# Between the SAGE layers of a graph kernel: products for the gathers first, residual products from a kept h

### What does this kernel compute?

```python
def _sage_layer(x, src, dst, Wl_i, bl_i, Wr_i):
    msg = x[src]
    agg = jax.ops.segment_sum(msg, dst, num_segments=N_NODES)
    cnt = jax.ops.segment_sum(jnp.ones((src.shape[0],), x.dtype), dst, num_segments=N_NODES)
    mean = agg / jnp.clip(cnt, 1.0)[:, None]
    return mean @ Wl_i + bl_i + x @ Wr_i
...
h = x
for i in range(N_LAYERS):
    h = _sage_layer(h, src, dst, Wl[i], bl[i], Wr[i])
    if i < N_LAYERS - 1:
        h = jax.nn.relu(h)
...
x = _layernorm(x + sage(x))      # then
x = _layernorm(x + cgconv(x, edge_attr))
```

### Which lines change?

Between the layers TensorE makes only `h @ Wl`, and the transposes of the next chunk are issued ahead of it. Relu writes every chunk to a region of its own, `h_all`, in the part of `pq` ahead of `res`. The residual products are made from `h_all` after all products for y, and ScalarE copies them to `res` behind the next layer's first indices. `hr` becomes two buffers; `acc` is cleared by one memset behind the last chunk instead of in seven pieces; the loops over chunks are unrolled. The rows for the later conversion of indices (`d_rows` and the like) move from `pq` to `work`, and that conversion waits for the residual products.

```diff
+        h_two = [work[:, k * 896:(k + 1) * 896].rearrange("p (u f) -> p u f", f=F) for k in range(2)]
+        h_all = pq[:, 0:NW * F].rearrange("p (w f) -> p w f", f=F)
...
-        d_rows = part(NC * P, i32)
...
+        d_rows = work[:, 3584:4480].bitcast(i32)
...
             # SyncE
             sp.wait_ge(s["ea_sorted"], 32)
+            sp.wait_ge(s["res_kept"], 4 * NCH)
...
             # TensorE
             def conv_columns():
                 pe.wait_ge(s["rowsf"], 1)
+                pe.wait_ge(s["res_kept"], NCH * 2)
...
-                with pe.Fori(0, NCH) as it:
+
+                def transposes(it):
                     c = layer * NCH + it
                     for k, wins in enumerate(QUADS):
                         pe.wait_ge(s["h_ready"], c * CW + wins[-1] + 1)
-                        pe.wait_ge(s["h_copied"], c * 2 + 1)
+                        pe.wait_ge(s["h_copied"], max(1, c * 2 + k))
                         for u in wins:
-                            last = te.transpose(ps_tr[:, u, :], hr[:, u, :], ident[:, :])
+                            last = te.transpose(ps_tr[:, u, :], h_two[it % 2][:, u, :], ident[:, :])
                         last.then_inc(s["h_transposed"], 1)
-                    for b, wins in enumerate(PAIRS):
-                        pe.wait_ge(s["h_copied"], c * 2 + b // 2 + 1 + 1)
-
-                        pe.wait_ge(s["prod_dve"] if b % 2 else s["prod_act"], (c + NCH) * 2 + 1)
+
+                def y_products(it):
+                    c = layer * NCH + it
+                    for k, wins in enumerate(QUADS):
+                        pe.wait_ge(s["h_copied"], c * 2 + k + 1 + 1)
+                        if it >= 2:
+                            pe.wait_ge(s["prod_dve"] if k else s["prod_act"], (NCH + c - 1) * 2 + 1)
                         for u in wins:
-                            last = te.matmul(ps_prod[:, u, :], lhsT=hT[:, u, :], rhs=w0_sb[:, layer + 1, :],
+                            last = te.matmul(ps_first(it % 2)[:, u, :], lhsT=h_all[:, it * CW + u, :], rhs=w0_sb[:, layer + 1, 0:F],
                                              start=True, stop=True)
                         last.then_inc(s["products"], 1)
+
+                def res_products(it):
+                    for k, wins in enumerate(QUADS):
+                        if it:
+                            pe.wait_ge(s["res_kept"], (layer * NCH + it - 1) * 2 + k + 1)
+                        for u in wins:
+                            last = te.matmul(ps_tr[:, u, :], lhsT=h_all[:, it * CW + u, :], rhs=w0_sb[:, layer + 1, F:2 * F],
+                                             start=True, stop=True)
+                        last.then_inc(s["res_ready"], 1)
+
+                transposes(0)
+                for it in range(NCH):
+                    if it + 1 < NCH:
+                        transposes(it + 1)
+                    y_products(it)
+                for it in range(NCH):
+                    res_products(it)
...
             # ScalarE
-                with act.Fori(0, NCH) as it:
-                    c = it + layer * NCH
-                    act.wait_ge(s["products"], (c + NCH) * 4 + 1)
+
+                def relu(it):
+                    c = layer * NCH + it
                     for k, wins in enumerate(QUADS):
                         act.wait_ge(s["h_transposed"], c * 2 + k + 1 + 1)
-                        alone(act)
-                        sc.activation(hT[:, wins[0]:wins[-1] + 1, :], ps_tr[:, wins[0]:wins[-1] + 1, :], ACT.Relu,
-                                      bias=blT_sb[:, layer:layer + 1]).then_inc(s["h_copied"], 1)
+                        sc.activation(h_all[:, it * CW + wins[0]:it * CW + wins[-1] + 1, :], ps_tr[:, wins[0]:wins[-1] + 1, :],
+                                      ACT.Relu, bias=blT_sb[:, layer:layer + 1]).then_inc(s["h_copied"], 1)
+
+                relu(0)
+                for it in range(NCH):
+                    c = layer * NCH + it
+                    if it + 1 < NCH:
+                        relu(it + 1)
                     act.wait_ge(s["y_free"], c + NCH)
-                    for b in (0, 2):
-                        act.wait_ge(s["products"], (c + NCH) * 4 + b + 1 + 1)
-                        w, n = PAIRS[b][0], len(PAIRS[b])
-                        sc.copy(y_staged(it % 2, w, n), ps_prod[:, w:w + n, 0:F])
-                        sc.copy(res[:, bass.ds(it * (CW * F) + w * F, n * F)].rearrange("p (u f) -> p u f", f=F),
-                                ps_prod[:, w:w + n, F:2 * F]).then_inc(s["prod_act"], 1)
+                    act.wait_ge(s["products"], c * 2 + 1)
+                    sc.copy(y_staged(it % 2, 0, 4), ps_first(it % 2)[:, 0:4, :]).then_inc(s["prod_act"], 2)
                 first_indices()
+                for it in range(NCH):
+                    for k, wins in enumerate(QUADS):
+                        act.wait_ge(s["res_ready"], (layer * NCH + it) * 2 + k + 1)
+                        sc.copy(chunk(res, it, F)[:, wins[0]:wins[-1] + 1, :], ps_tr[:, wins[0]:wins[-1] + 1, :])\
+                            .then_inc(s["res_kept"], 1)
...
             # VectorE
                 def new_h(it):
 
                     c = layer * NCH + it
-                    dve.wait_ge(s["h_transposed"], c * 2 + 1)
+                    dve.wait_ge(s["h_transposed"], max(1, c * 2 - 1))
                     for u in range(CW):
                         w = it * CW + u
                         v.scalar_tensor_tensor(
-                            out=hr[:, u, :], in0=acc[:, bass.ds(w * FA, F)], scalar=inv[:, bass.ds(w, 1)],
-                            in1=res[:, bass.ds(w * F, F)], op0=ALU.mult, op1=ALU.add).then_inc(s["h_ready"], 1)
-                    dve.wait_ge(s["h_ready"], (c + 1) * CW)
-                    v.tensor_copy(acc[:, bass.ds(it * (CW * FA), CW * FA)], zero[:, :].to_broadcast([P, CW * FA]))\
-                        .then_inc(s["acc_clear"], 1)
-
-                def copy_products(it):
+                            out=h_two[it % 2][:, u, :], in0=acc[:, w * FA:w * FA + F], scalar=inv[:, w:w + 1],
+                            in1=res[:, w * F:(w + 1) * F], op0=ALU.mult, op1=ALU.add).then_inc(s["h_ready"], 1)
+
+                def copy_y(it):
...
+                    dve.wait_ge(s["products"], c * 2 + 2)
+                    v.tensor_copy(y_staged(it % 2, 4, 3), ps_first(it % 2)[:, 4:7, :]).then_inc(s["prod_dve"], 2)
 
                 new_h(0)
-                with dve.Fori(1, NCH) as it:
-                    new_h(it)
-                    copy_products(it - 1)
-                copy_products(NCH - 1)
+                new_h(1)
+                for it in range(NCH):
+                    copy_y(it)
+                    if it + 2 < NCH:
+                        new_h(it + 2)
+                dve.wait_ge(s["h_ready"], (layer + 1) * NW)
+                v.memset(acc[:, :], 0.0).then_inc(s["acc_clear"], NCH)
```

More of the change, by code:

```diff
@@ L168, in build_gnn @@
         d_win = work[:, 5376:5376 + NT // 2].bitcast(bf16)
-        d_rows = part(NC * P, i32)
[L170 to L173, removed]
+        d_rows = work[:, 3584:4480].bitcast(i32)
+        s_rows = work[:, 4480:5376].bitcast(i32)
+        d_rowsf = work[:, 5376:6272]
+        s_rowsf = work[:, 8320:9216]
+        assert at[0] <= r_off and NC * P == 896
         ea_part = [pq[:, 2 * EA_C + k * EA_C // 2:2 * EA_C + (k + 1) * EA_C // 2].bitcast(bf16) for k in range(3)]
@@ L235, in build_gnn @@
             fl f_counted f_onehot f_rank f_pos f_scattered f_done
-            idx_ready landed onehots added_items summed iota_put h_ready h_transposed h_copied
+            idx_ready landed onehots added_items summed iota_put h_ready h_transposed h_copied res_ready res_kept
             prod_act prod_dve var_z rs_z coef_z x1_ready x1_tr x1_copied x1_prod p_done q_staged q_written x_kept acc_clear
@@ L276, in _ @@
         def _(sp):
-            for name, slots in (("products", NCH * 4 + 1), ("added_items", OHS), ("p_done", 4), ("q_free", 2), ("q_staged", 2), ("pre_ready", GB),
+            for name, slots in (("added_items", OHS), ("p_done", 4), ("q_free", 2), ("q_staged", 2), ("pre_ready", GB),
                                 ("added", GB), ("oh_copied", 2), ("agg", GB), ("agg_added", 2 * G)):
@@ L1208, in _ @@
                 dve.wait_ge(s["prod_dve"], (layer + 1) * (NCH * 2) + 1)
+                if layer:
+                    dve.wait_ge(s["res_kept"], layer * NCH * 2)
                 alone(dve)
@@ L1216, in new_h @@
                         v.scalar_tensor_tensor(
-                            out=hr[:, u, :], in0=acc[:, bass.ds(w * FA, F)], scalar=inv[:, bass.ds(w, 1)],
-                            in1=res[:, bass.ds(w * F, F)], op0=ALU.mult, op1=ALU.add).then_inc(s["h_ready"], 1)
-                    dve.wait_ge(s["h_ready"], (c + 1) * CW)
-                    v.tensor_copy(acc[:, bass.ds(it * (CW * FA), CW * FA)], zero[:, :].to_broadcast([P, CW * FA]))\
-                        .then_inc(s["acc_clear"], 1)
```

(15 more changed lines are left out.)

### What did one profiled run look like?

How to read it: one execution, slowest core, us unless ns; L and a number is a source line. 1 busy time by engine, 2 the same in 40 slices (tenths; PEclk the granted TensorE clock), 3 DMA queues, 4 the chain that set the end, 5 groups by cost and what they waited for, 6 DMA issues and landing times.

```text
span 5311.3 us, 58105 instructions
## 1 busy us (share of the span) xinstructions
PE 2307.9 (43%) x11759; PEld 1913.6 (36%) x11760; DVE 1955.6 (37%) x4275; ACT 1149.7 (22%) x2180; POOL 3185.3 (60%) x3248
## 2 busy tenths in 40 slices
PE   3323333334233333334323333335666677767670
PEld 3222323334232232334223233335445455545440
DVE  2111212223111122224223221226566666666667
ACT  1000000001000000001000000003566666666553
POOL 3666666664666666664666666661566666666544
PEclk7555566667556666666556565668888888888885
DMA  5111111111111111112223321111333333333320
GB/s 174 45 45 45 44 44 45 44 44 55 44 45 45 45 45 44 45 45 63 90 91 97 93 84 45 44 44 52 101 93 98 99 94 99 97 97 98 91 66 24
DMA packets 292199, 359.74 MB, mean 68 GB/s; under 512 B 174421, under 2 KB 222958, under 8 KB 291887
## 3 DMA queue, kind: packets, MB, share of 16 engines
q0 software_dynamic: 115728, 264.72, 17.4%
q1 hardware_dynamic: 174096, 90.83, 5.9%
q10 hardware_dynamic: 2352, 3.95, 0.3%
HBM read 314.20 MB, written 52.19 MB: 69 GB/s over the span
## 4 chain that ended last, share of the span: by engine, by line
another core or an unknown queue 42%; PE 17%; DVE 16%; issue 15%; DVEq 7%; DMA 1%; ACT 1%; POOL 0%; SPq 0%; ACTq 0%; POOLq 0%
PE ps L608 7%; DVE work L1153 5%; PE ps L705 3%; DVEq L1159 3%; PE ps L688 3%; DVE acc L1345 3%; DVE acc L1170 2%; DVE work L1355 1%; DVE work L1382 1%; PE ps L698 1%; PE ps L637 1%; PE ps L691 1%; DVEq L1163 1%; DVE work L1374 1%
## 5 line engine op out<-in xcount | busy, mean ns | idle before, releaser
L477 POOL DMA_INDIRECT gath<-y_dram,idx x2352 | 2232.0, 949 | 1349.5 <-issue 883.9
L608 PE MATMUL ps<-gath,work 128*128 x5952 | 1148.5, 369 | 2338.7 <-issue 1076.8
L608 PEld LDWEIGHTS ps<-gath,work 128*128 128x128 f32 x5952 | 1055.5, 274 | 2432.0 <-issue 2431.5
L1170 DVE TENSOR_TENSOR acc<-acc,ps 128x129 f32 x744 | 212.7, 286 | 2700.2 <-remote 2140.9
L496 POOL DMA_INDIRECT gath<-q_dram,idx x832 | 871.2, 1047 | 552.1 <-ACT idx L883 285.4
L792 ACT COPY idx<-srcT_sb 128x4 int32 (+1 forms) x579 | 111.8, 193 | 3276.2 <-remote 2342.1
L688 PE MATMUL ps<-pq,work 128*128 x1664 | 554.3, 435 | 143.3 <-issue 95.1
L1153 DVE SCALAR_TENSOR_TENSOR work<-ps,w_of,dstT_sb 128x512 f32<-128x512 f32 x753 | 559.9, 744 | 2.3 <-issue 2.3
L688 PEld LDWEIGHTS ps<-pq,work 128*128 128x128 f32 x1664 | 292.0, 219 | 263.5 <-issue 204.2
L1345 DVE TENSOR_TENSOR acc<-acc,ps 128x128 f32 x832 | 234.4, 282 | 352.6 <-remote 259.9
L1355 DVE TENSOR_TENSOR work<-ps,gath 128x1024 f32<-128x1024 f32 x208 | 254.0, 1221 | 151.6 <-remote 67.8
(11 more groups left out here) (206 smaller groups left out, 1454.9 us busy)
## 6 DMA issues: line engine op xcount, KB each, us to landing
gath<-y_dram,idx POOLq DMA_INDIRECT x2352
ea_sb<-ea_parts SPq DMA_DIRECT2D x832, 32.0 KB
ea_parts<-pq SPq DMA_DIRECT2D x128, 196.0 KB
gath<-q_dram,idx POOLq DMA_INDIRECT x832
y_dram<-work SPq DMA_DIRECT2D x21, 448.0 KB, 3.0
eaT_sorted<-in_eaT SPq DMA_DIRECT2D x2, 3136.0 KB
pq<-eaT_sorted SPq DMA_DIRECT2D x16, 392.0 KB
q_dram<-work SPq DMA_DIRECT2D x7, 896.0 KB, 4.1
```

The source lines that it names most:

```text
L477: pool.indirect_dma_start(msg[:, u, 0:F], None, y_dram, bass.IndirectOffsetOnAxis(ap=idx[:, u:u + 1], axis=0)).then_inc(s_quad[q], 16)
L608: last = te.matmul(ps[:, i % OHS, 0:FA], lhsT=oh4[:, i % OHS, u, :], rhs=gath[:, bass.ds(places[i] + u * FA, FA)], start=u == 0, stop=u == ...
L1170: v.tensor_tensor(a, a, ps[:, i % OHS, 0:FA], ALU.add).then_inc(s["added_items"], 1)
```

### How fast was the old version?

| | |
|---|---|
| Time, median of 3 runs | 5307.54 us (5298.67 to 5314.6) |
| The profiled execution | 5313.06 us; its span 5311.3 us |
| Busy share of the span | PE 43%, PEld 36%, DVE 37%, ACT 22%, POOL 60% |
| L477 POOL gathers from `y_dram` | 2352 in three layers, 2232.0 us, 949 ns each |
| L637 PE products between the layers | 196 records, 379 ns median |

### What was expected?

Stores were taken to bound the loop between layers at 3.71 us: six intervals shrinking from 4.65 save 5.6 us a boundary, the first store 0.8 more; two boundaries take about 12.8 off 5307.5, giving 5295 us, range 5282 to 5310.

### What happened to the run time?

The kernel needs nearly the same time, 0.33% more.

The changed kernel took 5326.24 us (median of 42 runs, 5287.57 to 5352.1) against 5309.9 us before (42 runs): a ratio of 1.0033, 95% interval 1.0021 to 1.0045, so slower by 11 to 24 us.

What follows compares the result with a forecast made beforehand.

Steps and rivals of the forecast that it cites:

- the overlap: Between layers: the next chunk's transposes run ahead, no engine needs over 3 us a chunk, stores bound the loop at 3.71 us.
- These boundaries: Two boundaries between layers: 5.6 us each from six shorter store intervals plus 0.8 us from the first store, about 12.8 us.
- work that moved behind the stores: At the next layer's start: about 13 us of TensorE falls into the first gathers' landing and seven buffers' slack, charged nothing.
- the forecast's way to the other side: Late first sums exhaust gather buffers: 13 us lost per boundary against 6.4 gained, about 5321 us; chance of slower 0.08.
- products a chunk: Between layers: a chunk of 128-wide products takes TensorE 1.80 us, as in the first stage.
- the first store: At each boundary: the first y store, behind two new h but half the products, comes perhaps 0.8 us earlier.
- the pace of the stores: Between layers: the seven y stores follow each other every 3.71 us instead of 4.65, saving 5.6 us a boundary.

### Why was the prediction wrong?

It forecast 5295 us (5282 to 5310), from 5307.5 less 12.8 us; measured were 5326.24, 16.3 us more than the 5309.9 before.

**The step that failed** is the overlap: that the next chunk's transposes would run ahead, that no engine would need over 3 us a chunk, and that the stores would then bound the loop at 3.71 us. The prediction added up each engine's work per chunk and took the largest sum for the pace, without following the order in which two engines' instructions wait for each other. VectorE copies chunk n's products before it makes the new h of chunk n+2; TensorE takes the transposes of n+1 before the products of n. So each new h waits for a copy, the copy for products, the products for transposes, and these for the new h before: 4.69 us a turn at the full clock, as slow as the 4.67 before the change. The transposes ran ahead of the products, but the way round was no shorter.

**Main cause of the outcome.** The halved products ran inside that closed chain, so they left TensorE idle instead of shortening it: 11.35 us busy in the first 18.5 us of a boundary, where it had been 15.76 of 19.1. Then its granted clock fell between the two levels (0.62 of 2.4 GHz in the second half, 1.00 before the change), products of a chunk took 3.16 us instead of 1.73, and turns of the chain 6.33. The stores came 5.34 us apart instead of 4.65, and the stretch from the end of a layer's sums to the next layer's first gather grew from 41.2 and 41.6 us to 44.4 and 44.2. These boundaries were to become 12.8 us shorter and became 5.8 longer, which is 18.6 us of the 31 by which the forecast missed; the third layer, below, adds 6.7. Two runs show the cause. With VectorE's new h of n+2 put ahead of its copy of n, and nothing else, the stores came 3.98 us apart, the boundaries fell to 36.8 and 35.9 us, and the kernel took 5297.01 us, 0.9987 of the time before (0.9966 to 1.0007): the loss was gone. With the order left closed and 1.5 us of useless products added in each of five chunks the clock was at 1.00 in the second half and both boundaries took 40.4 us; without them, on the same chip, the clock was at 0.69 and 0.79 there and the two boundaries took 46.1 and 44.3. The Trainium skill, "TensorE: Matmul & The Clock Gate", section "A second HAM failure mode: psum-queue depth-cycling", describes such a swing between the two clock levels from frequent short idle times between groups of matmuls, in a kernel that cycles through PSUM banks; this trace agrees, with idle times of 1.79 us in each chunk.

**The other cost** the prediction charged with nothing: work that moved behind the stores, which was to fall into the landing of the first gathers and the slack of seven gather buffers. For the second layer nothing was lost, but for another reason, and so by luck: the seven buffers did run out. With its first sums held until 35 us behind the first gather (1275.16 to 1310.50) GpSimd ran out of buffers and waited 5.88 us. It waits for its next indices in the kernel before as well, 465.7 us in 115 waits over the three layers against 468.8 after. How late the sums began does not show in the layer: with 6.5 us from first gather to first sums (the kernel before), 14.4 (new h put ahead of the copy), 18.4 (clearing and index conversion put forward), 20.9 (both) and 35.3 (the changed kernel) the second layer took 1155.9, 1158.5, 1154.4, 1157.1 and 1156.2 us, a spread without an order. So the forecast's way to the other side, gathers that run out of buffers, 13 us lost at each boundary and 5321 us in all, came near the time, but what it names cost no more in that layer than 0.3 us.

What cost time was the clearing of `acc` in one piece of 5.33 us: it pushed VectorE's add on x_sb over the third layer's first gather, which took 6.25 us instead of 3.02, and that layer took 1168.7 us against 1162.0. With the clearing back in pieces and the index conversion put forward the gather took 0.94 us and the layer 1161.9. With the add alone put ahead of the clearing, on another chip, the gather took 0.94 us and the layer 1169.6, against 1176.2 on that chip where the add followed the clearing and the gather took 7.44. Of the 6.7 us the gather itself explains 3.2; the rest was not taken apart. The Trainium skill, "SBUF — State Buffer", section "Who interferes with whom", says that a VectorE instruction with two SBUF inputs contends with a GpSimd instruction that reads SBUF, and one with at most one such input outside the two-port modes does not; the traces agree: the add held the gather, the clearing beside it left gathers at 0.94 and 0.95 us.

**What held:** 1.73 us of products a chunk at the full clock (forecast 1.80), the first store 0.9 us earlier (9.3 us behind the reciprocal before, 8.4 after; forecast 0.8), and the pace of the stores once the order lets them bound it, 3.98 us (forecast 3.71, from the shortest steps of the first stage, whose seven stores came 4.59 us apart on average). With new h put ahead of the copy the two boundaries were 10.1 us shorter than before the change, where 12.8 had been forecast.

**What stays open.** Boundaries and third layer account for 12.5 us in one execution of each kernel; the medians differ by 16, with an interval of 11 to 24. In the same two executions the stretch behind the third layer came out 10.3 us shorter after the change, and runs of one kernel spread by over 50 us; what makes this spread was not traced. By the ratios, putting new h ahead gave more than its boundaries show, 24 us against 15.9, within the intervals. Why late first sums cost the second layer nothing, and what made the third lose more than the gather was held, is not shown.

### What carries over to other kernels?

A software pipeline is as good as the program order of each engine in it: follow one item through all engines and back, and if the way round closes within one step, its length is the pace, whatever the busy times say. Where that chain stays closed, taking work from TensorE can cost time: here it left idle gaps, the granted clock fell to 0.62, and the chain took 6.33 us a turn instead of 4.69. Buffers are slack only where the waits show it: GpSimd had waited 115 times for its next indices before the change. And work that is put off has to be followed to what it pushes ahead of itself: here a clearing that disturbed nobody moved an add onto a gather.

### What did the runs show of the hardware?

- Two boundaries became 5.7 and 3.9 us shorter by six useless products in each of five chunks (46.1 and 44.3 to 40.4 us each, on the same chip); the granted clock in their second stretches went from 0.69 and 0.79 to 1.00.
- A 6.7 us two-input add on VectorE holds an indirect gather that GpSimd has begun until 0.8 us after the add's end, in each of the four profiles where the two meet (gathers of 3.02, 6.05, 6.25 and 7.44 us instead of 0.94); a 5.33 us memset does not.
- In the changed kernel, while gathers were being issued, VectorE's copy behind TensorE's last transpose of the index rows began 20 us after that transpose had ended, and the first sums waited for it. With new h put ahead of the copy, and the same code here, it began 3.6 us after. The rows of the changed kernel:

```profile
1284.33 3.22 PE L620 MATMUL ps<-ident,work 128*128 128x128 f32 x14 [3.45 <-issue]
...
1307.61 1.09 DVE L1223 CAST srcs<-ps 128x896 int32<-128x896 f32 x1 [29.74 <-issue]
...
1310.50 5.11 PE L611 MATMUL ps<-gath,work 128*128 x24 [22.95 <-issue]
```

  No run here isolates why.
